# A metaformer kernel in which every job's place is read from a table, pooled sums are taken two blocks at a time, and the first tokens are loaded before the constants

## The chip, the cores and the metric

The kernel runs on one core of a Trainium2 chip. The metric is the device time of one execution in microseconds (us); lower is better. The engines are named as in the profile: PE (matrix multiply), ACT (scalar engine), DVE (vector engine), POOL (GpSimd, which here only issues gathered and scattered transfers) and SP (which issues the plain transfers).

## What is computed

For each of 32 images of 256 channels and 64x64 = 4096 tokens:

```python
x = x + conv(ln_c(x))        # conv: pooled mean over tokens -> w1 -> relu -> w2 -> sigmoid gives, per
                             # channel, a0,b0,a1,b1; the result is max(y*a0 + b0, y*a1 + b1)
t = tokens(x)                # 4096 tokens of 256 channels
z = ln_t(t)
weights = z @ wr + br        # one router weight per token
sel = the 2047 tokens with the largest weights
y = (gelu(z[sel] @ w1 + b1) @ w2 + b2) * weights[sel]     # 256 -> 1024 -> 256
out = t + z, and y added at the selected tokens
```

## The kernel before, in words

An image is worked on over four periods. A period belongs to one image b, whose feed-forward network (FFN) it runs; beside it the same period does the earlier stages of the next images (offset 1, 2 and 3 from b) and the last results of the image before (offset -1). A period has 32 steps. A step on PE is one first product (`first_product`, L608, six matmuls of 512 columns) and one second product (`second_product`, L620, six more, of the step three back). A product is done as three, of high and low parts of the operands. On ACT a step is the GELU of the first product (L721) and its rounding to the high part (L727); on DVE it is `low_half` (L979), the low part `g_lo`. The first product of step s needs the GELU of step s-2, the second product needs `g_lo`.

All other work is cut into jobs, each with a kind, an image offset and a chunk number k. The kinds named below are:

- LT loads an image's tokens, N1 takes their statistics (DVE, L824), N1M the moments and three Newton steps, NORM normalizes (ACT, L659, four instructions for a chunk of 512 tokens) and sums the normalized tokens over the image on PE (L514, into four strips of a bank), SUM and SE1 to SE4 make the channel coefficients from it.
- LX loads the image by channels. CV transposes a chunk on PE (L473), makes the branch on ACT (L676) and on DVE (L874), and adds it into X (L880). N2 transposes X back to tokens and multiplies it with the router's weights on PE (L473, L564), copies on ACT (L650, L653) and takes statistics on DVE (L831).
- N2M, of four parts, makes the moments of these statistics (Newton steps L772 to L774), the scales (L891 to L895) and the router's keys (`round_keys`, L800 to L816).
- TK is a round of the search for the smallest selected key, eight in all: DVE compares and counts (L911, L916), PE sums the counts over the partitions (L573), and the next round on DVE needs that sum. RANK1 and RANK2 turn the result into places of rows.
- ZS scales the tokens for the output (DVE L849 for chunks 0 to 3, ACT L708 for 4 to 7), DO writes them out, SC scatters the selected rows (POOL, L440, 32 indirect transfers for an image), RL loads 512 of the rows back, XN normalizes them (ACT, L686), XT transposes them to channels (PE L473, ACT L693, DVE L969), and YT turns the FFN's result back to tokens (ACT L701, PE L473, DVE L962) before FS adds it to the output (POOL, L452).

`plan()` puts each job on each engine at a place in half steps. A negative place lies in an earlier period: -31 is step 1 of the period before the image's own. Each engine runs its jobs strictly in the order of these places, and semaphores, not places, make it wait. So a job that waits holds up all that is behind it on that engine. The places come from a few numbers in `AT` (the first place of a kind and the distance from chunk to chunk), with fixed offsets between the engines of a job.

PE's results for ACT and DVE, apart from the two products, go to a ring of three PSUM banks (`aux_ps`). `bank_uses` lists the uses in PE's order; before PE writes a bank, `bank_of` waits until the use three back has been read. A CV, N2, XT, YT, NORM or RANK1 takes two uses, a TK takes one.

28 periods hold all five offsets. 27 of them are a loop of three at a time; the others are written out, as are those in which the pipeline fills and drains. The engines jump back at the end of each third period.

Of the kernel before, what the change touches and what calls it, by code (L numbers as in the profile page):

```python
# [16 lines left out]
LAG = 3  # L17
# [3 lines left out]
AUX = 3  # L21
TURN = 3
# [6 lines left out]
AT = dict(LT=-92.5, LTd=2, N1=-88, N1d=2, N1M=-72.5, NORM=-70.5, NORMd=1.5, SUM=-58, SE=-57.5,  # L29
          CV=-54, N2=-52.5, CVd=2.5, LX=-61, N2M=-33.5, TK=-31, TKd=1.4, ZS=-31.5, ZSd=1.5, RANK=-19.8,  # L30
          SC=-17.5, SCd=1.0)


def plan(chunks, fchunks, steps):

    slots = {e: [[] for _ in range(2 * steps)] for e in ("SP", "POOL", "PE", "ACT", "DVE")}

    def put(stage, k, **at):
        for engine, step in at.items():
            periods, slot = divmod(int(round(2 * step)), 2 * steps)  # L40
            slots[engine][slot].append((stage, -periods, k))

    hb = steps // fchunks
    for f in range(fchunks):
        t = hb * f
        put("RL", f, SP=t - 4 if f == 0 else t - 6)
        put("XN", f, ACT=t - 2.5)
        put("XT", f, PE=t - 1.5, ACT=t - 1.5, DVE=t - 1)
        put("YT", f, ACT=t + hb + LAG - 0.5, PE=t + hb + LAG + 0.5, DVE=t + hb + LAG + 1)
        put("FS", f, POOL=t + hb + LAG + 2)  # L50
    for k in range(chunks):
        t = AT["CV"] + AT["CVd"] * k
        put("LX", k, SP=AT["LX"] + AT["CVd"] * k)
        put("CV", k, PE=t, ACT=t, DVE=t + 0.5)
    for k in range(chunks):
        t = AT["N2"] + AT["CVd"] * k
        put("N2", k, PE=t, ACT=t, DVE=t + 0.5)
    put("LF", 0, PE=AT["N2"] + AT["CVd"] * chunks - 1)
    for i in range(4):
        put("N2M", i, DVE=AT["N2M"] + 0.5 * i)  # L60
    for r in range(8):
        t = AT["TK"] + AT["TKd"] * r
        put("TK", r, DVE=t, PE=t + 0.5)
    put("RANK1", 0, DVE=AT["RANK"], PE=AT["RANK"] + 0.5)
    for i in range(2):
        put("RANK2", i, DVE=AT["RANK"] + 1 + 0.5 * i)
    for k in range(chunks):
        t = AT["ZS"] + AT["ZSd"] * k
        put("ZS", k, **{"DVE" if k < chunks // 2 else "ACT": t})
        put("DO", k, SP=t + 2)  # L70
        put("SC", k, POOL=AT["SC"] + AT["SCd"] * k)
    for k in range(chunks):
        put("LT", k, SP=AT["LT"] + AT["LTd"] * k)
        put("N1", k, DVE=AT["N1"] + AT["N1d"] * k)
    for i in range(2):
        put("N1M", i, DVE=AT["N1M"] + 0.5 * i)
    for k in range(chunks):
        t = AT["NORM"] + AT["NORMd"] * k
        put("NORM", k, ACT=t)
    put("NORM", 0, PE=AT["SUM"])  # L80
    put("SUM", 0, DVE=AT["SUM"] + 0.5, PE=AT["SUM"] + 0.5)
    t = AT["SE"]
    put("SE1", 0, DVE=t, PE=t + 0.5, ACT=t + 0.5)
    put("SE2", 0, DVE=t + 1, PE=t + 1.5)
    put("SE3", 0, DVE=t + 2, ACT=t + 2)
    put("SE4", 0, DVE=t + 2.5)
    return slots


def bank_uses(plan_, steps, offsets):  # L90

    uses = []
    for slot in range(2 * steps):
        for job in plan_["PE"][slot]:
            if job[1] in offsets and job[0] in ("XT", "YT", "N2", "CV", "NORM", "RANK1"):
                uses += [job + (h,) for h in range(2)]
            elif job[1] in offsets and job[0] == "TK":
                uses.append(job + (0,))
# [3 lines left out]
def metaformer_kernel(nc, x, x_tokens, conv_w1, conv_b1, conv_w2, conv_b2, router_w, router_b, ffn_w1, ffn_b1,  # L102
# [21 lines left out]
    PLAN = plan(CHUNKS, FCHUNKS, STEPS)  # L124
# [5 lines left out]
    with ctx:  # L130
# [141 lines left out]
        TAIL = 8  # L272
# [33 lines left out]
        def run(eng, period):  # L306
# [749 lines left out]
```

## Time and profile before

| | us |
|---|---|
| median of 3 runs | 4460.35 (4459.35 to 4462.04) |
| the profiled execution's own time | 4460.69 |
| its span, first to last instruction | 4458.6 |
| PE busy | 4096.6 (92%) |
| DVE busy | 3418.2 (77%) |
| ACT busy | 3226.9 (72%) |
| POOL busy | 1608.6 (36%) |

The profile covers one execution. A matmul's record runs on while the next one has begun, so PE's busy share says little of how full it is; the start times do. An idle time is put down to the instruction whose semaphore came last.

### The profile page before, as it was taken

Reading aid. Unit: us, or ns where it says so; the run is one execution under the profiler, and the core shown is the slowest. Engines: PE = TensorE matmul, PEld = TensorE weight load, DVE = VectorE, ACT = ScalarE, POOL = GpSimd, SP = SyncE. Lnnn points to the kernel's source line nnn. Section 1 sums busy time; section 2 is a strip of 40 time slices with the busy share of each in tenths; the row PEclk is TensorE's granted clock in tenths of the full one; section 3 lists DMA queues with packets and bytes.
Section 4 is the critical chain, followed back from the end, with each engine's and each line's share of the span. In section 5 each row is a group of like instructions: output and inputs, shape, how many; then the busy total and the mean of one; then the engine's idle time right before and its main releaser. Section 6 shows DMA issues by size and latency. Waiting matters only on the chain.

```text
span 4458.6 us, 87381 instructions
## 1 busy us (share of the span) xinstructions
PE 4096.6 (92%) x25924; PEld 3303.9 (74%) x25924; DVE 3418.2 (77%) x9262; ACT 3226.9 (72%) x5954; POOL 1608.6 (36%) x1541
## 2 busy tenths in 40 slices
PE   3599999999999999999999999999999999999989
PEld 2477777777777777777777777777777777777777
DVE  5787778788778787777787778777878887778653
ACT  3577777767777777777777777767777777777755
POOL 0233234443334442334433244433344432344441
PEclk8699999999999999999999999999999999999999
DMA  4444443344433444443444444444434444434320
GB/s 136 143 151 160 148 135 130 129 157 160 146 130 130 136 156 160 137 139 125 142 155 160 133 136 134 140 153 157 138 126 136 149 152 157 137 127 135 114 99 30
DMA packets 436244, 615.02 MB, mean 138 GB/s; under 512 B 42689, under 2 KB 314755, under 8 KB 435741
## 3 DMA queue, kind: packets, MB, share of 16 engines
q1 hardware_dynamic: 362012, 473.43, 33.0%
q0 software_dynamic: 73728, 135.56, 8.6%
q8 instruction: 233, 3.82, 0.4%
q14 instruction: 271, 2.21, 0.2%
HBM read 339.15 MB, written 337.64 MB: 152 GB/s over the span
## 4 chain that ended last, share of the span: by engine, by line
PE 61%; DVE 17%; ACT 11%; issue 8%; POOL 1%; DMA 1%; DVEq 1%; SPq 0%; ACTq 0%; POOLq 0%
PE psum L608 23%; PE psum L620 20%; PE psum L473 10%; PE psum L514 3%; ACT un L686 3%; PE psum L564 2%; ACT T L659 2%; DVE above L911 2%; ACT g L721 2%; DVE stats L824 2%; DVE rows L962 2%; DVE g_lo L979 1%; ACT g_hi L727 1%; POOL x_table L440 1%; DVE branch L874 1%
## 5 line engine op out<-in xcount | busy, mean ns | idle before, releaser
L452 POOL DMA_INDIRECT out<-rows x512 | 538.8, 1052 | 2211.0 <-DVE rows L962 2013.1
L440 POOL DMA_INDIRECT x_table<-T,index x1024 | 1068.7, 1044 | 635.8 <-issue 615.4
L721 ACT ACTIVATE g<-psum,fb 128x512 f32<-128x512 f32 x1024 | 701.4, 685 | 809.6 <-PE psum L608 659.0
L608 PE MATMUL psum<-xs_hi,w_hi 128*128 128x512 f32 x2048 | 862.5, 421 | 7.7 <-issue 4.8
L620 PE MATMUL psum<-g_hi,w_hi 128*128 128x512 f32 x2048 | 852.4, 416 | 0.1
L608 PE MATMUL psum<-xs_lo,w_hi 128*128 128x512 f32 x2048 | 813.2, 397 | 0.0
L620 PE MATMUL psum<-g_hi,w_lo 128*128 128x512 f32 x2048 | 813.1, 397 | 0.0
L620 PE MATMUL psum<-g_lo,w_hi 128*128 128x512 f32 x2048 | 812.3, 397 | 0.0
L608 PE MATMUL psum<-xs_hi,w_lo 128*128 128x512 f32 x2048 | 809.6, 395 | 0.0
L979 DVE TENSOR_TENSOR g_lo<-g,g_hi 128x512 fp32r<-128x512 f32 x1024 | 691.2, 682 | 115.3 <-ACT g_hi L727 62.3
L727 ACT CAST g_hi<-g 128x512 fp32r<-128x512 f32 x1024 | 635.8, 621 | 18.2
L831 DVE BATCH_NORM_STATS2 stats<-T 128x6 f32<-128x256 f32 x1024 | 361.1, 414 | 236.3 <-ACT T L650 234.4
L659 ACT ACTIVATE T<-T,offset,rstd 128x256 f32<-128x256 f32 x1024 | 529.6, 593 | 0.0
L874 DVE SCALAR_TENSOR_TENSOR branch<-psum,coef,branch 128x512 f32<-128x512 f32 x512 | 364.9, 748 | 172.5 <-ACT branch L676 171.0
L620 PEld LDWEIGHTS psum<-g_hi,w_hi 128*128 128x128 f32 x2048 | 392.9, 192 | 117.9 <-issue 37.4
L608 PEld LDWEIGHTS psum<-xs_hi,w_hi 128*128 128x128 f32 x2048 | 392.0, 191 | 103.0 <-issue 22.8
L620 PEld LDWEIGHTS psum<-g_hi,w_lo 128*128 128x128 f32 x2048 | 392.4, 192 | 88.8
L608 PEld LDWEIGHTS psum<-xs_lo,w_hi 128*128 128x128 f32 x2048 | 390.0, 190 | 88.4
L620 PEld LDWEIGHTS psum<-g_lo,w_hi 128*128 128x128 f32 x2048 | 393.8, 192 | 72.3
L608 PEld LDWEIGHTS psum<-xs_hi,w_lo 128*128 128x128 f32 x2048 | 390.5, 191 | 63.8
L676 ACT ACTIVATE branch<-psum,coef 128x512 f32<-128x512 f32 x512 | 373.6, 775 | 49.7 <-PE psum L473 48.8
L824 DVE BATCH_NORM_STATS2 stats<-T 128x6 f32<-128x256 f32 x1024 | 357.5, 412 | 12.9 <-DMA T<-x_tokens 10.5
(119 smaller groups left out, 5509.1 us busy)
## 6 DMA issues: line engine op xcount, KB each, us to landing
T<-x_tokens SPq DMA_DIRECT2D x256, 512.0 KB, 5.1
X<-x SPq DMA_DIRECT2D x256, 512.0 KB, 4.4
out<-T SPq DMA_DIRECT2D x256, 512.0 KB, 3.4
rows<-x_table SPq DMA_DIRECT2D x128, 520.0 KB, 4.3
x_table<-T,index POOLq DMA_INDIRECT x1024
out<-rows POOLq DMA_INDIRECT x512, 2.7
T<-ffn_w SPq DMA_DIRECT2D x2, 1024.0 KB, 6.5
cw<-conv_w SPq DMA_DIRECT2D x2, 128.0 KB, 2.2
```

Source lines behind the costliest of these rows:

```text
L440: pool.indirect_dma_start(x_table[q], IndirectOffsetOnAxis(ap=index[:, j:j + 1], axis=0), T[q][:, j, :], None, bounds_check=CHOSEN - 1, oo ...
L452: pool.indirect_dma_start(out, IndirectOffsetOnAxis(ap=row_id, axis=0), rows[k][:, i, 0:C], None, bounds_check=ROWS - 1, oob_is_err=False) ...
L473: return nc.tensor.matmul(out, src, ident[:], is_transpose=True, skip_group_check=True, **flags)
L608: m = nc.tensor.matmul(bank[:], w[:, half, h * P:(h + 1) * P], v[f % 2][:, half, :], start=(n == 0), stop=(n == 5))
L620: m = nc.tensor.matmul(y_ps[half][:], w[:, h, half * P:(half + 1) * P], v[:], start=(h == 0 and n == 0), stop=(h == HB - 1 and n == 2))
L659: a = nc.scalar.activation(row, row, ACT.Identity, bias=offset1[:, j:j + 1], scale=rstd[0][:, j:j + 1])
L676: nc.scalar.activation(branch[h][:], p.bank(job, h)[:], ACT.Identity, bias=coef[:, h, 3:4], scale=coef[:, h, 2:3]).then_inc(s_branch, 1)
L721: nc.scalar.activation(fresh[:], h_ps[s % 2][:], ACT.Gelu_apprx_tanh, bias=fb1[:, h:h + 1]).then_inc(s_g, 1)
L727: nc.scalar.copy(g_hi[s % HI_RING][:], fresh[:]).then_inc(s_ghi, 1)
L824: ins = nc.vector.bn_stats(stats[0][:, j, :], T[q][:, j, 0:C])
L874: nc.vector.scalar_tensor_tensor(branch[h][:], p.bank(job, h)[:], coef[:, h, 0:1], branch[h][:], ALU.mult, ALU.max).then_inc(s_max, 1)
L979: nc.vector.tensor_tensor(g_lo[place(q, s, LO_RING)][:], g[place(q, s, G_RING)][:], g_hi[s % HI_RING][:].bitcast(F32), ALU.subtract).then_ ...
```

## The change

There are four edits.

1. `AT` becomes a table with an entry for each kind and engine, which lists a place for every chunk; `plan()` only files them. The distances between chunks and between the engines of a job are now free. Of its lines these are shown, with the place before as a comment:

```python
    ("N2M", "DVE"): (-34.5, -34, -32.5, -32.5),                       # -33.5, -33, -32.5, -32
    ("TK", "DVE"): (-32.5, -29.5, -28, -27, -27, -25, -24, -21),      # -31, -29.5, -28, -27, -25.5, ...
    ("ZS", "DVE"): (-31, -29.5, -26.5, -25.5),                        # -31.5, -30, -28.5, -27
    ("XT", "DVE"): (-1.5, 7, 15, 22.5),                               # -1, 7, 15, 23
    ("YT", "DVE"): (13, 20.5, 29, 37),                                # 12, 20, 28, 36
    ("CV", "PE"): (-55, -51.5, -48.5, -48, -47, -41.5, -40, -38.5),   # -54 and every 2.5 on
    ("N2", "PE"): (-52.5, -50, -47.5, -45, -42.5, -39, -37, -35),     # -52.5 and every 2.5 on
    ("YT", "PE"): (12, 20.5, 28, 36),                                 # 11.5, 19.5, 27.5, 35.5
    ("YT", "ACT"): (10, 17, 26, 34),                                  # 10.5, 18.5, 26.5, 34.5
    ("NORM", "ACT"): (-70.5, -69.5, -67, -65.5, -65.5, -63.5, -59.5, -59),  # -70.5 and every 1.5 on
    ("SC", "POOL"): (-18.5, -18.5, -18.5, -18.5, -18.5, -18.5, -12.5, -12.5),  # -17.5 and every 1 on
```

2. The pooled sums take two blocks of tokens in one matmul of 512 columns, and one bank, in place of one block of 256 columns and two banks. SUM on DVE is one copy in place of two.
3. RANK1 takes one bank for both of its results.
4. The eight token loads of image 0 are issued before the constants, and no longer at their LT places.

```diff
-                    for h in range(2):
-                        bank = bank_of(p, job, h)
-                        for c in range(CHUNKS // 2):
-                            chunk = CHUNKS // 2 * h + c
-                            pe.wait_ge(s_norm, CHUNKS * b + chunk + 1)
-                            for i in range(4):
-                                m = nc.tensor.matmul(bank[32 * i:32 * (i + 1), 0:C], ones_c[:],
-                                                     T[q][:, 4 * chunk + i, 0:C], start=(c == 0),
...
+                    bank = bank_of(p, job, 0)
+                    for n in range(BLOCKS // 2):
+                        if n % 2 == 0:
+                            pe.wait_ge(s_norm, CHUNKS * b + n // 2 + 1)
+                        i = n % 4
+                        m = nc.tensor.matmul(bank[32 * i:32 * (i + 1), :], ones_c[:],
+                                             T[q][:, 2 * n:2 * n + 2, 0:C], start=(n < 4),
...
-                    nc.tensor.matmul(bank_of(p, job, 0)[:, 0:2 * BLOCKS], tri[:], both, start=True, stop=True)
-                    nc.tensor.matmul(bank_of(p, job, 1)[:, 0:2 * BLOCKS], ones_b[:], both,
+                    bank = bank_of(p, job, 0)
+                    nc.tensor.matmul(bank[:, 0:2 * BLOCKS], tri[:], both, start=True, stop=True)
+                    nc.tensor.matmul(bank[:, 2 * BLOCKS:4 * BLOCKS], ones_b[:], both,
...
+            for k in range(CHUNKS):
+                load_tokens(0, 0, k)
             n = 0
             for dst, width in ((ident[:], P), (tri_f, P), (digits[:].rearrange("p k d -> p (k d)"), 4 * DIGITS),
```

What this does to the order is shown at three places; line numbers of the changed kernel are two or three higher.

The first is on DVE around XT of chunk 0, near the end of a period (steps 29 to 31). Before:

```order
L787 TENSOR_SCALAR rstd<-norm_tmp 128x32
L772 TENSOR_TENSOR norm_tmp<-rstd 128x32
L773 SCALAR_TENSOR_TENSOR norm_tmp<-norm_tmp 128x32
L774 SCALAR_TENSOR_TENSOR rstd<-norm_tmp,rstd 128x32
L969 TENSOR_TENSOR xs_lo<-psum,xs_hi 128x512 x2
L772 TENSOR_TENSOR norm_tmp<-rstd 128x32
```

After:

```order
L774 TENSOR_TENSOR norm_tmp<-rstd 128x32
L775 SCALAR_TENSOR_TENSOR norm_tmp<-norm_tmp 128x32
L776 SCALAR_TENSOR_TENSOR rstd<-norm_tmp,rstd 128x32
L982 TENSOR_TENSOR g_lo<-g,g_hi 128x512
L972 TENSOR_TENSOR xs_lo<-psum,xs_hi 128x512 x2
L982 TENSOR_TENSOR g_lo<-g,g_hi 128x512
L893 SCALAR_TENSOR_TENSOR z_offset<-mean,rstd 128x32
```

Two of the three Newton steps stood behind `xs_lo`; now all three stand ahead of it.

The second is on DVE a little later, from the last instructions of `round_keys` to the first count of TK. Before:

```order
L815 MEMSET base 128x1
L816 CAST digit_key<-tmp 128x32
L979 TENSOR_TENSOR g_lo<-g,g_hi 128x512
L849 TENSOR_SCALAR T<-T,z_scale,z_offset 128x256 x4
L911 SCALAR_TENSOR_TENSOR above<-digit_key,base,digits 128x480
L916 TENSOR_REDUCE count<-above 128x15
L979 TENSOR_TENSOR g_lo<-g,g_hi 128x512
```

After:

```order
L817 MEMSET base 128x1
L818 CAST digit_key<-tmp 128x32
L913 SCALAR_TENSOR_TENSOR above<-digit_key,base,digits 128x480
L918 TENSOR_REDUCE count<-above 128x15
L982 TENSOR_TENSOR g_lo<-g,g_hi 128x512
L851 TENSOR_SCALAR T<-T,z_scale,z_offset 128x256 x4
L982 TENSOR_TENSOR g_lo<-g,g_hi 128x512 x2
```

The count moved ahead of a `g_lo` and of the four instructions of ZS. It also moved across the end of the period, where every third time the loop jumps back: before, `round_keys` stood behind that end, now the count still stands ahead of it.

The third is on ACT at the same time, from the second `xs_hi` of XT to the GELU of step 0 of the next period (the row without tiles, L321 or L319, is the end of the loop's body). Before:

```order
L693 CAST xs_hi<-psum 128x512
L717 REGISTER_ALU
L721 ACTIVATE g<-psum,fb 128x512
L727 CAST g_hi<-g 128x512
L659 ACTIVATE T<-T,offset,rstd 128x256 x4
L321 ISA
L719 REGISTER_ALU
L721 ACTIVATE g<-psum,fb 128x512
```

After:

```order
L695 CAST xs_hi<-psum 128x512
L729 CAST g_hi<-g 128x512
L661 ACTIVATE T<-T,offset,rstd 128x256 x8
L719 REGISTER_ALU
L723 ACTIVATE g<-psum,fb 128x512
L729 CAST g_hi<-g 128x512
L319 ISA
L721 REGISTER_ALU
L723 ACTIVATE g<-psum,fb 128x512
```

Two chunks of NORM, eight instructions, now stand ahead of the GELU of step 31, where one stood behind it.

## Rows read from the trace of the kernel before

**Rows 1.** Page, part 1: busy time, share of the span, instructions.
```profile
PE 4096.6 (92%) x25924; PEld 3303.9 (74%) x25924; DVE 3418.2 (77%) x9262; ACT 3226.9 (72%) x5954; POOL 1608.6 (36%) x1541
```

**Rows 2.** Chain of work that ended last, longest pieces: start, us, what.
```profile
246.81 3.59 PE psum L514 x64
...
1986.66 3.59 PE psum L514 x64
...
2389.34 3.59 PE psum L514 x64
...
4131.26 3.59 PE psum L514 x64
```

**Rows 3.** Waits, three periods, 1986.66 to 2389.34: us, times, longest.
```profile
PE psum L573 <- DVE count L916: 13.0, 6, 5.7
...
PE psum L579 <- DVE branch L874: 3.6, 3, 1.2
...
PE psum L473 <- DVE rows L962: 2.2, 3, 0.7
PE psum L473 <- DVE xs_lo L969: 1.8, 3, 0.6
```

**Rows 4.** Timeline of PE at two period starts: start, us, [idle before].
```profile
2106.29 0.19 PE L573 MATMUL psum<-count,ones_b 128*128 128x15 bf16 x1 [5.72 <-DVE count L916]
...
2240.00 0.18 PE L573 MATMUL psum<-count,ones_b 128*128 128x15 bf16 x1 [3.11 <-DVE count L916]
```

**Rows 5.** Windows: stretch, us, busy of each engine, then PEclk, DMA.
```profile
2106.40:2111.50 5.10, 5.10 (x13) 4.10 (x13) 3.87 (x11) 2.33 (x4) 0.00 (x0) 0.52 1.01 313
2240.10:2244.50 4.40, 4.40 (x13) 3.48 (x13) 3.88 (x11) 2.34 (x4) 0.00 (x0) 0.61 1.00 317
2228.10:2230.90 2.80, 2.80 (x15) 2.18 (x13) 1.16 (x2) 2.77 (x7) 0.00 (x0) 1.00 0.00 0
```

**Rows 6.** Timeline of DVE around the same period starts.
```profile
2100.64 0.19 DVE L800 TENSOR_TENSOR tmp<-rstd,psum 128x32 f32<-128x32 f32 x1 [2.89 <-issue]
...
2229.74 1.29 DVE L969 TENSOR_TENSOR xs_lo<-psum,xs_hi 128x512 fp32r<-128x512 f32 x2 [2.45 <-ACT xs_hi L693]
2230.95 0.18 DVE L772 TENSOR_TENSOR norm_tmp<-rstd 128x32 f32<-128x32 f32 x1
...
2236.56 0.69 DVE L979 TENSOR_TENSOR g_lo<-g,g_hi 128x512 fp32r<-128x512 f32 x1 [0.26 <-DVE digit_key L816]
2237.17 1.38 DVE L849 TENSOR_SCALAR T<-T,z_scale,z_offset 128x256 f32<-128x256 f32 x4
```

**Rows 7.** Groups by form, three periods: count, busy us, mean ns, idle before.
```profile
L659 ACT ACTIVATE T<-T,offset,rstd 128x256 f32<-128x256 f32 x96 | 49.8, 594 | 0.0
...
L962 DVE SCALAR_TENSOR_TENSOR rows<-psum,rows 128x256 f32<-128x256 f32 x48 | 19.9, 477 | 5.6 <-PE psum L473 5.6
...
L916 DVE TENSOR_REDUCE count<-above 128x15 bf16<-128x480 bf16 x24 | 15.7, 656 | 0.8
```

**Rows 8.** Timeline of PE: the router's product and the pooled sums.
```profile
2160.54 0.64 PE L564 MATMUL psum<-X,rw_c 128*32 128x128 f32 x16
...
2256.20 3.66 PE L514 MATMUL psum<-T,ones_c 128*32 128x256 f32 x64
```

**Rows 9.** Chain of work, 0 to 60: start, us, what.
```profile
10.89 5.86 DMA x_table<-spare_row
16.77 0.40 SPq L357
...
22.80 8.80 DMA T<-x_tokens
```

**Rows 10.** Timeline, all engines, 0 to 60: the first statistics.
```profile
21.35 11.68 DVE L824 BATCH_NORM_STATS2 stats<-T 128x6 f32<-128x256 f32 x32 [10.52 <-DMA T<-x_tokens]
```

**Rows 11.** Chain of work, 60 to 240, two chunks of CV.
```profile
87.51 1.42 DVE X L880 x2
...
95.59 1.42 DVE X L880 x2
```

**Rows 12.** Waits of PE, 4000 to the end: us, times, longest.
```profile
PE psum L473 <- ACT un L686: 10.6, 1, 10.6
```

More of the change, by code:

```diff
@@ L26 @@
 EPS_T = 1e-5
[L29 to L34, printed above, removed]
+AT = {
[30 rows of a table added]
+    ("NORM", "ACT"): (-70.5, -69.5, -67, -65.5, -65.5, -63.5, -59.5, -59),
+    ("NORM", "PE"): (-58,),
+    ("SUM", "DVE"): (-58,),
+    ("SUM", "PE"): (-57.5,),
+    ("SE1", "DVE"): (-57.5,),
+    ("SE1", "PE"): (-57,),
+    ("SE1", "ACT"): (-56.5,),
+    ("SE2", "DVE"): (-57,),
+    ("SE2", "PE"): (-56,),
+    ("SE3", "DVE"): (-56.5,),
+    ("SE3", "ACT"): (-56.5,),
+    ("SE4", "DVE"): (-55.5,),
+}
@@ L36, in plan @@
+def plan(chunks, steps):
     slots = {e: [[] for _ in range(2 * steps)] for e in ("SP", "POOL", "PE", "ACT", "DVE")}
-    def put(stage, k, **at):
-        for engine, step in at.items():
-            periods, slot = divmod(int(round(2 * step)), 2 * steps)
+    for (stage, engine), at in AT.items():
+        first = chunks // 2 if (stage, engine) == ("ZS", "ACT") else 0
+        for k, step in enumerate(at, first):
+            periods, slot = divmod(int(2 * step), 2 * steps)
             slots[engine][slot].append((stage, -periods, k))
-    hb = steps // fchunks
@@ L44, in plan @@
[L44 to L57, printed above, removed]
@@ L58, in plan @@
-    put("LF", 0, PE=AT["N2"] + AT["CVd"] * chunks - 1)
-    for i in range(4):
[L60 to L84, printed above, removed]
@@ L85, in plan @@
-    put("SE3", 0, DVE=t + 2, ACT=t + 2)
-    put("SE4", 0, DVE=t + 2.5)
     return slots
@@ L94, in bank_uses @@
         for job in plan_["PE"][slot]:
-            if job[1] in offsets and job[0] in ("XT", "YT", "N2", "CV", "NORM", "RANK1"):
+            if job[1] in offsets and job[0] in ("XT", "YT", "N2", "CV"):
                 uses += [job + (h,) for h in range(2)]
-            elif job[1] in offsets and job[0] == "TK":
+            elif job[1] in offsets and job[0] in ("TK", "RANK1", "NORM"):
                 uses.append(job + (0,))
@@ L123, in metaformer_kernel @@
     assert IMAGES > 2 * AHEAD
-    PLAN = plan(CHUNKS, FCHUNKS, STEPS)
+    PLAN = plan(CHUNKS, STEPS)
     xT = x.rearrange("b (h p) t -> b p h t", p=P)
@@ L271, in metaformer_kernel @@
         block = ctx.enter_context(nc.Block())
-        TAIL = 8
+        TAIL = 12
         FIRST_FULL, N_FULL = 1, IMAGES - AHEAD - 1
@@ L313, in run @@
             full = Period(None, 0, FULL, tail, used)
-            assert full.tail() == tail and len(full.uses) % AUX == 0
+            assert full.tail() == tail and TURN % AUX == 0
             peeled = (N_FULL - 1) % TURN + 1
@@ L317, in run @@
                 period(Period(b, b % TURN, FULL, tail, used))
+                used += len(full.uses)
             b0 = FIRST_FULL + peeled
@@ L322, in run @@
                                 max_val=FIRST_FULL + N_FULL - 1)
-                    period(Period(b, (b0 + k) % TURN, FULL, tail, used))
+                    period(Period(b, (b0 + k) % TURN, FULL, tail, used + k * len(full.uses)))
             last = FIRST_FULL + N_FULL
@@ L381, in period @@
                         b, q = p.image(off)
+                        if kind == "LT" and type(b) is int and b == 0:
+                            continue
                         if kind == "LT":
@@ L840, in stage @@
                 elif kind == "SUM":
-                    for h in range(2):
-                        dve.wait_ge(s_part, 2 * b + h + 1)
-                        nc.vector.tensor_copy(sums[:, h, :], p.bank(("NORM", off, 0), h)[:, 0:C]).then_inc(s_sums, 1)
+                    dve.wait_ge(s_part, b + 1)
+                    nc.vector.tensor_copy(sums[:].rearrange("p n c -> p (n c)"),
+                                          p.bank(("NORM", off, 0))[:]).then_inc(s_sums, 1)
                 elif kind == "ZS":
@@ L923, in stage @@
                     dve.wait_ge(s_tot, (ROUNDS + 1) * (b + 1))
-                    ranks, totals = p.bank(("RANK1", off, 0)), p.bank(("RANK1", off, 0), 1)
+                    bank = p.bank(("RANK1", off, 0))
+                    ranks, totals = bank[:, 0:2 * BLOCKS], bank[:, 2 * BLOCKS:4 * BLOCKS]
                     for i in range(2):
```

11 lines of the change are left out of this document (5 added, 6 removed), and 20 rows, old and new, of the table AT.

## The prediction

> **What bounds the kernel now.** I read the page first. PE is busy 92% of the span, DVE 77% and ACT 72% [rows 1], so PE should set the time, and the question is how much of PE's time is waiting. The chain of waits gives the length of a period: the pooled sums L514 come once in each, at 246.81 in the first and at 4131.26 in the last that has them, 29 periods on, so a period takes (4131.26 - 246.81) / 29 = 133.95 us [rows 2]. Three periods of the loop, 1986.66 to 2389.34, take 402.68, or 134.2 each [rows 2].
>
> Then I took the list of waits over just those three periods. Of PE's waits the reader should see that they are few and repeat: L573 for the counts of TK 13.0 us, L579 (the second matmul of RANK1) for a bank that CV held 3.6, L473 for the banks of YT and XT 2.2 and 1.8 [rows 3]. That is 20.6 us, or 6.9 a period. The timeline shows what is in the 13.0: at the start of each period PE stands before L573, 3.11 us in an ordinary period and 5.72 where the loop has just jumped back [rows 4].
>
> Idle time isn't all that these cost. Twelve matmuls of a full step lie in 2.80 us [rows 5], so one takes 0.233 us, although its record is longer; the record of the last one before a wait hides part of the wait. I add 0.15 us for each of some 6.5 waits in a period, an estimate, 1.0 in all. And behind the long wait the granted clock falls: 0.52 and 0.61 over the next 5.10 and 4.40 us, against 1.00 in a stretch without waits [rows 5], that is, much of it is spent at 1.2 and not 2.4 GHz. Thirteen matmuls took 5.10 and 4.40 us there, at full rate 13 x 0.233 = 3.03; so 2.07 and 1.37 us are lost, in the mean of one loop end and two ordinary ones (2.07 + 2 x 1.37) / 3 = 1.6.
>
> A period thus holds 6.9 + 1.0 + 1.6 = 9.5 us that are not PE's work, and without any wait would be about 124.5.
>
> **The change part by part.** *The wait for the first count.* DVE makes that count late because it stood idle 2.45 us for ACT before `xs_lo` at 2229.74, and only then ran the last two Newton steps, from 2230.95 [rows 6]. The new order runs these (six short instructions, about 1.6 us up to the next `g_lo`) ahead of `xs_lo`, in that idle time. It also puts ZS (1.3 of the 1.38 us shown) and one `g_lo` (from 2236.56 to 2237.17, 0.6, and the 0.26 that it waited) behind the count [rows 6]. The count comes 1.6 + 1.3 + 0.6 + 0.3 = 3.8 us earlier, against a wait of 3.11 [rows 4]. At a loop end 2.89 us of the wait are the jump, which DVE made just before `round_keys` [rows 6]; now the count is ahead of it, so 6.7 us are won against 5.72 [rows 4]. I take both waits as gone and the clock as held, since L579 waits up to 1.2 us [rows 3] and no fall follows there. What is late next is that `g_lo`: PE needs it for the second product at step 2, about 3 us behind TK, which covers it in ordinary periods and barely at a loop end.
>
> *The smaller waits.* RANK1's second bank is no longer asked for, and its one bank was last YT's, not CV's: 1.2 a period goes. N2 of chunk 0 comes ahead of YT, so its banks are no longer those of TK and YT: 0.7. XT of chunk 3 stands half a step ahead of CV of chunk 5, with a second product (1.4) between, more than the 0.6 waited there. TK's third round comes before YT on DVE, which takes the rest of L573's waits [rows 3].
>
> *What comes instead.* DVE's fourth count has YT and a `g_lo` between it and the third: 4 x 0.477 + 0.6 + 0.4 + about 2 x 0.656 = 4.2 us [rows 6, 7], and PE has one first and one second product there, 2.8 [rows 5]. If the third count came just in time, PE waits up to 1.4. On ACT two chunks of NORM precede the GELU of step 31: 8 x 0.594 = 4.8 nominal, after `xs_hi` and a rounding; with these about 6.5, and PE has four products or 5.6 until it needs that GELU, so 0 to 0.9 [rows 5, 7]. CV of chunks 2, 3 and 4 follow close, each 2.8 on DVE, and N2 of chunk 2 asks for their banks: 0 to 1. I take 1.5 a period for all of it, between 0 and 3.3, because I went through the new order with these durations and found each of them within half a microsecond of being covered.
>
> *The pooled sums.* 16 matmuls of 512 columns in place of 32 of 256. The trace has 64 records in 3.66 us, 57 ns each at 256 columns, and the router's product 16 in 0.64, 40 ns each at 128 [rows 8]. Per column it is at worst proportional: 32 x 114 ns = 3.66, nothing won. On the line through both points 512 columns take 91 ns: 2.9, so 0.7 won. I take 0.25, nearer to nothing, because the row that is changed is the wider one. SUM's copy on DVE hides beside the second product. The Trainium skill, page "TensorE: Matmul & The Clock Gate", section "Back-to-back issue gap", gives a matmul a fixed 2.5 ns beside its columns; by it, 32 records fewer would give 0.08 us a period, some 2 us in all and not 7. No run here has shown 512 columns in a strip yet.
>
> So a period loses 9.5 - 1.5 + 0.25 = 8.25, call it 8.3, and takes 125.7. Times 29: 241 us.
>
> *The start.* The loads of image 0 were issued from 16.77, behind constants and the rows of zeros, and the last landed at 31.6 (22.80 + 8.80) [rows 9], 14.8 after the first issue. Issued at 0.75 they land by 15.6, but the constants, of which DVE waits, queue behind them and land at about 16; then the 11.68 us of statistics [rows 10] run without gaps and end at 28.4 in place of 33.1. The zero rows, 5.86 after issue [rows 9], land by 24 and hold nobody. 5 us won; between 0 (if the constants come much later than the tokens) and 6.
>
> *The filling of the pipeline.* For image 0 each chunk of CV takes 8.1 us (87.51 to 95.59 [rows 11]), because transposes, branch and N2 take turns. In the new order CV of chunks 3, 4, 6 and 7 don't stand behind N2 of the chunk before; their cycle is DVE's own work and a branch, about 3.6, 4.5 saved on each, 18 in all. I take 14, as chunk 4 still needs banks of N2. The first period's wait for TK goes too, 6 (at least the 5.72 of [rows 4], as no second product covers it). 20, between 5 and 25.
>
> *The end.* PE waits 10.6 us for the last image's rows [rows 12], which wait for POOL's scatter. SC now stands in one block ahead of FS of chunk 1: 6 us, between 0 and 10.6; and the waits of period 30 give 3.
>
> *Placed at nothing:* later DO transfers (SP never waits for a step, and FS waits for DO a whole period later), 32 scatters in a row (they end some 8 us before XN wants the rows), the fewer uses of the ring.
>
> Sum: 241 + 5 + 20 + 9 = 275. From the profiled 4460.7 (span 4458.6 and 2.1 around it; the median is 4460.35, 0.3 lower) that gives 4185. One within 0.2%, about 9 us, couldn't be told from no change.
>
> **The rivals.**
>
> *New waits eat a third (0.14).* As above, but 5 us a period come back: ACT is then 2 us behind at the period's end, the GELU of step 31 comes late, and RANK2 with two chunks of N1 on DVE hold up `xs_lo` of chunk 2, whose bank CV wants. For it: nominal durations add up to that, and both engines would be at 80 to 85% of the shorter period [rows 1]. Against: records of a busy engine overlap, so nominal durations are too long. 29 x 3.5 = 101 more: 4286.
>
> *Nothing comes instead (0.12).* Residual 0: 29 x 1.5 = 44 less: 4141; with the 0.7 of the pooled sums 4128.
>
> *The scatter sets the pace (0.02).* If POOL's 32 transfers, RL and XN were a chain that already fills a period, only start and end would move: 4430 to 4455. For it: the 10.6 us at the end [rows 12]. Against: PE shows no such wait in three periods [rows 3]. Half of this case I count as no change.
>
> *Slower: ACT waits at the head of its queue (0.04).* In the new table five ACT jobs stand ahead of the half step in which PE makes their input: YT of chunk 1 at step 17, whose last product PE makes at step 18, XT 1, SE3, CV 6 and N2 7. While ACT waits, its GELUs wait too, and PE needs them two steps on. If each held ACT a full step (2 x 1.4 = 2.8) and none were made up, 14 us a period: 4185 + 29 x 14 = 4591. It decides from 275 / 29 = 9.5 us a period, 1.9 for each place. Against: two steps of room are 5.6 us, and ACT is idle a quarter of the time [rows 1]. The Trainium skill, same page, section "Architectural detail", calls ACT and DVE strictly first in, first out; the trace agrees in that DVE's 2.45 us before `xs_lo` held the Newton steps, which needed nothing from ACT [rows 6].
>
> **How the numbers follow.** The forecast has 0.68, with a range of its own of 4145 to 4235 (residual 0 to 3 a period, filling and end at their bounds). With the rivals on both sides 4120 to 4290 holds at least 8 in 10. Faster 0.95, the same 0.01, slower 0.04.
>
> **What would show it.** L573's waits should fall from 13.0 us in three periods to under 4, with none above 1.5, and the granted clock should stay 1.00 over the starts of periods; L579's waits vanish; the pooled sums come 126 us apart; statistics of image 0 end near 28; the pooled sums of 246.81 [rows 2] come near 222. Wrong would be: a wait over 3 us left in each period, with the clock falling behind it; ACT idle for PE products while PE waits for GELUs; a period above 130.

## The result, and the profile after

The changed kernel takes 4168.56 us (median of 4 runs, 4167.15 to 4170.78) against 4460.1 before: a ratio of 0.9346, 95% interval 0.933 to 0.9362. The forecast was 4185, in a range of 4120 to 4290.

The page of the changed kernel (busy time; granted clock in 40 slices; shares of the chain of waits):

```profile
PE 4012.1 (96%) x24900; PEld 3209.9 (77%) x24900; DVE 3404.3 (82%) x9230; ACT 3201.2 (77%) x5954; POOL 1572.9 (38%) x1541
...
PEclk8699999999999999999999999999999999999999
...
PE 86%; ACT 6%; DVE 4%; issue 3%; POOL 1%; SPq 0%; DMA 0%; POOLq 0%; DVEq 0%; ACTq 0%
```

The chain that ended last runs through PE for 86% of the span. DVE and ACT do almost the same work as before [rows 1] in a span 293 us shorter, so their shares rise; PE's own busy time falls by 84 us, with the same products to make.

The pooled sums once more give the period. The chain of work (start, us, what):

```profile
232.58 4.52 PE psum L515 x32
...
1728.59 3.90 PE psum L515 x32
...
3848.40 4.15 PE psum L515 x32
```

(3848.40 - 232.58) / 29 = 124.68 us a period, where it was 133.95 [rows 2]. So of the 293 us by which the span shrank (4458.6 to 4165.6) 29 x 9.27 = 268.8 lie in the periods, 246.81 - 232.58 = 14.2 ahead of them, and the rest, 10, behind them.

PE's waits in three periods, 1728.59 to 2102.94 (us, times, longest), answer to [rows 3]:

```profile
PE psum L574 <- DVE count L918: 0.6, 1, 0.6
PE psum L610 <- ACT g L723: 0.4, 2, 0.2
PE psum L610 <- issue: 0.3, 1, 0.3
PE psum L622 <- ACT un L703: 0.2, 1, 0.2
```

They add up to 1.5 us. The list of the kernel before has two small rows that [rows 3] leaves out, so it adds up to 21.7:

```profile
PE psum L473 <- DVE count L916: 0.9, 3, 0.3
PE psum L608 <- issue: 0.2, 1, 0.2
```

The windows of the same three periods, then of each (us; busy of PE, PEld, DVE, ACT, POOL; granted clock; DMA):

```profile
1728.59:2102.94 374.35, 372.71 (x2339) 298.79 (x2342) 318.23 (x865) 299.04 (x559) 147.19 (x145) 1.00 0.47 153
1728.59:1852.67 124.08, 124.01 (x783) 99.63 (x786) 105.94 (x289) 99.71 (x187) 49.09 (x49) 1.00 0.47 154
1852.67:1979.00 126.33, 124.86 (x783) 99.52 (x783) 106.21 (x289) 100.26 (x188) 49.12 (x49) 1.00 0.47 152
1979.00:2102.90 123.90, 123.81 (x783) 99.60 (x783) 106.03 (x289) 99.04 (x186) 48.93 (x49) 1.00 0.47 154
```

The three periods of [rows 3] in the kernel before, in the same form:

```profile
1986.66:2389.34 402.68, 380.49 (x2434) 307.02 (x2438) 319.21 (x868) 301.27 (x559) 150.60 (x144) 0.98 0.44 143
```

The clock is 1.00 all through, so the 0.52 and 0.61 of [rows 5] are gone too. The middle period holds the loop's jump and is 2.3 us longer than its neighbours: that is what the jump still costs. Without idle time a period would take 372.71 / 3 = 124.2, where I had estimated 124.5.

### The profile page after: what moved, and what is told of

Read it like the earlier page. It is cut to its first block, busy times and chain, and to the rows that moved or that the text cites. A ratio compares the mean times of both kernels' runs of the same rounds, so it can differ in the third digit from the quotient of the medians.

```text
span 4165.6 us, 85204 instructions
## 1 busy us (share of the span) xinstructions
PE 4012.1 (96%) x24900; PEld 3209.9 (77%) x24900; DVE 3404.3 (82%) x9230; ACT 3201.2 (77%) x5954; POOL 1572.9 (38%) x1541
## 4 chain that ended last, share of the span: by engine, by line
PE 86%; ACT 6%; DVE 4%; issue 3%; POOL 1%; SPq 0%; DMA 0%; POOLq 0%; DVEq 0%; ACTq 0%
PE psum L610 31%; PE psum L622 31%; PE psum L475 15%; ACT T L661 4%; PE psum L565 3%; PE psum L515 3%; POOL x_table L442 1%; ACT g L723 1%; PE psum L503 1%; PE psum L526 1%; DVE stats L826 1%; ACT g_hi L729 0%; DVE g_lo L982 0%; DVE above L913 0%; DVE T L851 0%
## 5 line engine op out<-in xcount | busy, mean ns | idle before, releaser
L442 POOL DMA_INDIRECT x_table<-T,index x1024 | 1039.6, 1015 | 560.1 <-issue 557.1
L610 PE MATMUL psum<-xs_hi,w_hi 128*128 128x512 f32 x2048 | 850.9, 415 | 14.7 <-DVE xs_lo L972 5.7
L610 PE MATMUL psum<-xs_lo,w_hi 128*128 128x512 f32 x2048 | 803.2, 392 | 0.0
L610 PE MATMUL psum<-xs_hi,w_lo 128*128 128x512 f32 x2048 | 801.2, 391 | 0.0
L622 PE MATMUL psum<-g_hi,w_lo 128*128 128x512 f32 x2048 | 801.1, 391 | 0.0
L622 PE MATMUL psum<-g_lo,w_hi 128*128 128x512 f32 x2048 | 799.8, 391 | 0.0
L678 ACT ACTIVATE branch<-psum,coef 128x512 f32<-128x512 f32 x512 | 371.3, 775 | 227.3 <-PE psum L475 176.5
L833 DVE BATCH_NORM_STATS2 stats<-T 128x6 f32<-128x256 f32 x1024 | 358.4, 412 | 145.4 <-ACT T L652 145.3
L882 DVE SCALAR_TENSOR_TENSOR X<-branch,coef,X 128x512 f32<-128x512 f32 x512 | 359.6, 743 | 0.0
```

Of the source, the lines that this page charges most:

```text
L442: pool.indirect_dma_start(x_table[q], IndirectOffsetOnAxis(ap=index[:, j:j + 1], axis=0), T[q][:, j, :], None, bounds_check=CHOSEN - 1, oo ...
L610: m = nc.tensor.matmul(bank[:], w[:, half, h * P:(h + 1) * P], v[f % 2][:, half, :], start=(n == 0), stop=(n == 5))
L622: m = nc.tensor.matmul(y_ps[half][:], w[:, h, half * P:(half + 1) * P], v[:], start=(h == 0 and n == 0), stop=(h == HB - 1 and n == 2))
L678: nc.scalar.activation(branch[h][:], p.bank(job, h)[:], ACT.Identity, bias=coef[:, h, 3:4], scale=coef[:, h, 2:3]).then_inc(s_branch, 1)
L882: nc.vector.scalar_tensor_tensor(at, branch[h][:], coef[:, h, 1:2], at, ALU.add, ALU.add).then_inc(s_x2, 1)
```

## The experiments

Twelve kernels ran, each against the kernel before on the same chip; the labels are the headings. A period is always worked out as above, from the first and the last pooled sums of the chain of work.

### table_only

The kernel before with the new table and its `plan()`; pooled sums and RANK1 keep two banks, the tokens their place.

```diff
-AT = dict(LT=-92.5, LTd=2, N1=-88, N1d=2, N1M=-72.5, NORM=-70.5, NORMd=1.5, SUM=-58, SE=-57.5,
+AT = {
...
-PLAN = plan(CHUNKS, FCHUNKS, STEPS)
+PLAN = plan(CHUNKS, STEPS)
```

> The new table of places alone on the kernel before: pooled sums and RANK1 with two banks each, tokens of image 0 loaded after the constants. Theory (the order of the jobs is all of the gain in a period): a period of 124.7 to 125.2 us, total 4168 to 4185. Rival (the banks carry part of it): RANK1's wait of 1.2 us for CV's bank comes back, 1.3 a period, about 40 in all, total near 4210.

4170.45 us (4170.06 to 4170.69), ratio 0.9352 (0.9336 to 0.9367), and a period of 124.69. The table alone makes 290 of the 292 us. Its period is that of the changed kernel to 0.01 us, so the forms with one bank add nothing to it on balance (for what may stand behind that balance, see consts_norm7). The 1.9 us between the medians are less than the ranges tell apart; in the traces the first pooled sums start 2.4 us apart (234.91 and 232.51), which is about what the earlier statistics of image 0 gave (below).

### banks_only

The other part by itself: pooled sums of 512 columns and one bank, RANK1 in one bank, at the old places, tokens at their old place.

> The pooled sums of 512 columns with one bank and RANK1 with one bank, in the old places, tokens after the constants. Theory: the wait of 1.2 us before L579 vanishes and is a true loss of PE, so about 1.3 x 29 = 38 us less than before, 4420. Rival: it is absorbed by the wait for the first count of TK, which grows by as much, and the time stays within 9 us of 4460.

4421.54 us (4413.82 to 4425.08), ratio 0.9909 (0.9893 to 0.9926): 39 less. PE's waits in the stretch of [rows 3]:

```profile
PE psum L574 <- DVE count L918: 12.8, 6, 5.7
PE psum L475 <- DVE rows L965: 2.2, 3, 0.7
PE psum L475 <- DVE xs_lo L972: 1.9, 3, 0.6
```

L579's 3.6 us are gone and nothing came for them: 1.2 a period, as its step says. So the same edit is worth 39 us in the old order and nothing in the new one: table_only, with two banks, has no wait for CV's `branch` at RANK1 either. The parts of this change don't add.

### count_early

The kernel before, and only the first term of the prediction: N2M and the first count of TK go ahead of XT and ZS on DVE.

```diff
-        put("N2M", i, DVE=AT["N2M"] + 0.5 * i)
+        put("N2M", i, DVE=(-33.5, -33.5, -32.5, -32.5)[i])
...
-        put("TK", r, DVE=t, PE=t + 0.5)
+        put("TK", r, DVE=t if r else -32.5, PE=t + 0.5)
```

> The kernel before with three places changed, all on DVE: the last Newton steps (N2M 1) ahead of XT of chunk 0, round_keys (N2M 3) and the first count of TK half a step before the period's end, ahead of g_lo and ZS. Theory: the waits of 3.11 and 5.72 us at the start of a period vanish and the clock stays at 1.00 there; 4.0 + 0.15 + 1.6 = 5.7 a period, 29 x 5.7 = 166 less, total 4285 to 4305. Rival (DVE has no room, the wait moves to the next rounds of TK or to a g_lo): half of that or less, above 4375.

4369.84 us (4367.35 to 4371.57), ratio 0.9798 (0.9782 to 0.9815). 90 us and not 166, between its two readings. PE's waits and its timeline in the stretch of [rows 3]:

```profile
PE psum L573 <- DVE count L916: 7.0, 6, 2.9
PE psum L579 <- DVE branch L874: 3.6, 3, 1.2
PE psum L473 <- DVE rows L962: 2.2, 3, 0.7
```

```profile
2070.01 0.18 PE L573 MATMUL psum<-count,ones_b 128*128 128x15 bf16 x1 [2.86 <-DVE count L916]
```

The waits of [rows 4] are gone, and the granted clock is 1.00 over the three periods, behind the 2.86 too (2070 to 2078). But the second round of TK waits in their place, 2.86 behind the jump and 1.46 and 1.60 otherwise. The gain per period is 90 / 29 = 3.1: all waits of PE together fell from 21.7 to 16.7 in three periods, 1.7 each. The other 1.4 is near what the prediction gave to the clock, 1.6; this run doesn't show by itself that it is the clock's.

### count_early2

The second round of TK half a step later on PE, and ZS of chunk 1 behind it on DVE.

```diff
-        put("TK", r, DVE=t if r else -32.5, PE=t + 0.5)
+        put("TK", r, DVE=t if r else -32.5, PE=t + (1 if r == 1 else 0.5))
...
-        t = AT["ZS"] + AT["ZSd"] * k
+        t = AT["ZS"] + AT["ZSd"] * k + (0.5 if k == 1 else 0)
```

> As count_early, and in addition the second ZS chunk on DVE and the second round of TK on PE half a step later (ZS 1 then stands behind the second count). count_early still showed waits of 1.5 to 2.9 us, now before the second round. Theory (each round of TK has its own little room, and ZS 1 in front of the second count used it up): these waits fall to 0.4 or less, 1.6 to 2.0 a period, about 50 less than count_early's 4370, so 4310 to 4325. Rival (PE simply gets ahead of DVE by as much as it can, and the wait moves on to the third round): within 15 us of 4370.

A miss: 4395.83 us (4395.25 to 4399.91), ratio 0.9857 (0.984 to 0.9873), 26 slower than count_early. Waits of PE, its timeline, and its windows:

```profile
PE psum L573 <- DVE count L916: 5.6, 3, 1.9
...
PE psum L620 <- ACT un L701: 3.5, 3, 2.1
```

```profile
2214.03 0.50 PE L620 MATMUL psum<-g_hi,w_hi 128*128 128x512 f32 x1 [0.65 <-ACT un L701]
2221.31 0.18 PE L573 MATMUL psum<-count,ones_b 128*128 128x15 bf16 x1 [1.88 <-DVE count L916]
```

```profile
2091.00:2095.00 4.00, 4.00 (x19) 3.17 (x19) 3.90 (x11) 2.36 (x5) 2.93 (x3) 1.00 0.87 315
2222.00:2226.00 4.00, 4.00 (x13) 2.88 (x12) 3.68 (x9) 2.70 (x5) 2.56 (x3) 0.59 0.81 287
```

The second round's wait is gone, and the third round waits 1.9 in every period; the first second product of a slice also waits until ACT has copied the finished slice before it out of its bank (`un`, YT's job on ACT), which I had not named at all. All waits together are 19.9 in three periods, against 16.7 in count_early. The clock now falls to 0.59 behind waits of 0.65 and 1.88, though not behind the 1.86 at 2090.82, nor in the third period behind 0.79 and 1.87 (1.00 from 2353.60 to 2358.00).

### count_banks_yt

count_early2, the forms with one bank, and all of YT half a step later on PE and DVE.

```diff
-        put("YT", f, ACT=t + hb + LAG - 0.5, PE=t + hb + LAG + 0.5, DVE=t + hb + LAG + 1)
+        put("YT", f, ACT=t + hb + LAG - 0.5, PE=t + hb + LAG + 1, DVE=t + hb + LAG + 1.5)
```

> count_early2 with the one-bank forms of RANK1 and of the pooled sums, and YT half a step later on PE and DVE, so that N2 of chunk 0 stands ahead of YT. All other places are the old ones. Theory (waits of one period add up): 1.3 for RANK1 and 1.4 for N2's banks a period less, 80 in all, 4235 to 4245. Rival: one of them was hidden behind the other, 4260 or more.

A miss: 4393.67 us (4391.84 to 4394.34), ratio 0.9853 (0.9837 to 0.9869), 2 less than count_early2. PE's waits in the same stretch:

```profile
PE psum L475 <- DVE rows L965: 7.8, 7, 1.5
PE psum L622 <- ACT un L703: 3.4, 3, 2.1
PE psum L574 <- DVE count L918: 3.2, 6, 0.8
...
```

PE waits less for the counts, but `rows`, which frees YT's banks for the transposes of others, now comes later, and those wait for it seven times.

### turn_only

count_early2, with slice 3 of YT behind the third count, as in the new table; slices 0 to 2 stay.

```diff
-        put("YT", f, ACT=t + hb + LAG - 0.5, PE=t + hb + LAG + 0.5, DVE=t + hb + LAG + 1)
+        put("YT", f, ACT=(10.5, 18.5, 26.5, 34)[f], PE=(11.5, 19.5, 27.5, 36)[f], DVE=(12, 20, 28, 37)[f])
```

> The kernel of count_early2 (two banks for the pooled sums and counts), with one more set of places changed: the last transposed slice YT of an image (slice 3) stands on ACT, PE and DVE after the third bisection count of the next image instead of before it (ACT 34, PE 36, DVE 37), as it does in the new table. Chain theory: what is left in count_early2 at a period's head (L573 waits of 1.9 and the second product's wait of 2.1 for ACT's YT eviction) is one chain, count, YT, next count, so that turning it removes both: PE waits per period fall from about 5 to under 2, period about 128.5, time 4300 to 4330. Rival, that the order of NORM and CV on ACT is needed as well: the wait only moves to another product of the same stretch, and the time stays at 4360 to 4396.

4365.12 us (4364.89 to 4368.1), ratio 0.9786 (0.9771 to 0.9801): 31 less than count_early2, which is (131.83 - 130.76) x 29 by their periods, but far from 4300 to 4330: it lies in the second reading's 4360 to 4396. Waits of PE and the window of one ordinary period:

```profile
PE psum L573 <- DVE count L916: 4.9, 6, 0.9
PE psum L579 <- DVE branch L874: 3.6, 3, 1.2
PE psum L473 <- DVE rows L962: 2.2, 3, 0.7
...
PE psum L620 <- ACT un L701: 1.4, 1, 1.4
```

```profile
2080.91:2210.88 129.97, 125.31 (x815) 100.96 (x818) 106.21 (x290) 100.11 (x186) 51.23 (x49) 1.00 0.45 147
```

Turning it helped: no wait for a count is over 0.9 now, and ACT's copy holds PE once in three periods. What stays is six waits of 0.3 to 1.2 us, spread over a period: 129.97 - 125.31 = 4.66 us of idle time at full clock. PE's busy time is 125.31 against 123.81 in the changed kernel at the same clock. The 32 records more of the old pooled sums don't make this, as table_only has them too and is busy for 123.75 and 123.87 us in its periods without a jump. I put the 1.5 us down to waits that records hide, by estimate 0.25 for each of the six.

### turn_places

turn_only, the forms with one bank, and YT of slice 0 later: half a step on PE (11.5 to 12) and, as in the new table, a whole one on DVE (12 to 13).

> The kernel of turn_only with the one-bank forms of pooled sums and counts (banks_only's part), and YT of slice 0 half a step later on PE and DVE so that chunk 0 of N2 goes ahead of it. Chain theory: turn_only's time less the 3.6 us wait for the pooled sums of each of 29 periods, less what banks_only gave (39 us): 4220 to 4290. If the parts only work together (the rest of the table, NORM and CV on ACT, is what makes room), it gives under 20 us against turn_only and stays above 4340.

The second reading hit: 4361.03 us (4357.35 to 4362.43), ratio 0.9776 (0.9761 to 0.9791), 4 less than turn_only. PE's waits, one wait for `rows` in its timeline, and windows behind this wait in four periods one after another (it is 1.53, 1.53, 1.50 and 1.52):

```profile
PE psum L574 <- DVE count L918: 5.0, 6, 0.9
PE psum L475 <- DVE rows L965: 4.6, 3, 1.5
...
```

```profile
2105.18 0.66 PE L475 MATMUL psum<-ident,T 128*128 128x128 f32 x4 [1.53 <-DVE rows L965]
```

```profile
1974.00:1978.00 4.00, 3.90 (x19) 3.26 (x20) 3.60 (x12) 2.76 (x5) 2.56 (x3) 1.00 0.21 76
2106.00:2110.00 4.00, 3.95 (x13) 3.15 (x14) 3.60 (x12) 2.13 (x4) 2.61 (x3) 0.62 0.23 80
2236.80:2240.80 4.00, 3.84 (x18) 3.23 (x19) 3.64 (x12) 2.76 (x5) 2.50 (x3) 1.00 0.21 75
2366.00:2370.00 4.00, 3.81 (x11) 3.08 (x12) 3.67 (x12) 1.50 (x3) 2.46 (x3) 0.57 0.20 72
```

RANK1's wait is gone (it was 3.6), and the wait for `rows` has grown by 2.4; in two of the four periods the clock fell behind it. One explanation is that PE, which no longer stops at RANK1, comes earlier to a bank that isn't free earlier; the other is that YT of slice 0 moved. The record speaks for the move of YT: in banks_only, with the same banks and YT in its old place, the waits for `rows` stayed at 2.2, and here the wait has gone from N2's transposes to those of CV (`ident,T`) just ahead of RANK1, where turn_only has none for `rows`.

### count_late

The other direction: the changed kernel with the three old places on DVE.

```diff
-    ("N2M", "DVE"): (-34.5, -34, -32.5, -32.5),
-    ("TK", "DVE"): (-32.5, -29.5, -28, -27, -27, -25, -24, -21),
+    ("N2M", "DVE"): (-33.5, -33, -32.5, -32),
+    ("TK", "DVE"): (-31, -29.5, -28, -27, -27, -25, -24, -21),
...
-    ("ZS", "DVE"): (-31, -29.5, -26.5, -25.5),
+    ("ZS", "DVE"): (-31.5, -29.5, -26.5, -25.5),
```

> The changed kernel with the places of N2M, of the first TK and of the first ZS on DVE set back to the old ones, all else new. Theory: the count comes 3.8 us later than in the changed kernel, 6.7 at a loop end; with about 1.5 us of room that is a wait of 2.3 and 5.2, mean 3.3, and a fallen clock behind it, 1.3: 4.6 a period, total near 4300. Rival (the gain lies in the rest of the table): below 4200.

4348.13 us (4346.76 to 4350.81), ratio 0.9749 (0.9733 to 0.9765): 180 more than the changed kernel, so in the new order these places are worth twice what the similar ones of count_early are worth in the old one. Waits of PE over three periods, and windows behind two of them:

```profile
PE psum L574 <- DVE count L918: 13.8, 3, 6.3
```

```profile
2049.20:2053.00 3.80, 3.73 (x10) 2.95 (x11) 3.70 (x11) 0.65 (x1) 0.00 (x0) 0.50 1.02 303
2179.40:2183.00 3.60, 3.58 (x10) 2.84 (x11) 3.50 (x10) 0.69 (x1) 0.00 (x0) 0.60 1.02 301
```

One wait a period, of 3.75 or 6.30, and the clock falls behind it in all three periods (0.60 again in the third), as in [rows 4, 5]. The time is 48 more than the 4300 that I expected, because I had given the count 1.5 us of room: the waits are about as long as the count is late by the prediction (3.8, and 6.7 at a loop end), so it had 0 to 0.4. The first and last pooled sums start at 236.33 and 4024.05, so a period takes 130.61, 5.9 more than in the changed kernel. Of these 13.8 / 3 = 4.6 are idle; the other 1.3 is near the 1.6 that the prediction gave to the clock.

### scatter_old

The changed kernel with the old places of SC and FS on POOL.

```diff
-    ("FS", "POOL"): (13.5, 23.5, 28.5, 28.5),
+    ("FS", "POOL"): (13, 21, 29, 37,),
...
-    ("SC", "POOL"): (-18.5, -18.5, -18.5, -18.5, -18.5, -18.5, -12.5, -12.5),
+    ("SC", "POOL"): (-17.5, -16.5, -15.5, -14.5, -13.5, -12.5, -11.5, -10.5,),
```

> The changed kernel, with the places of the scatter (SC and FS on GpSimd) of the kernel before. The prediction's step says that the earlier, even places are worth 6 us once, at the end, where PE's wait for the last rows was 10.6 us and is now 3.8, and nothing in the periods: 4173 to 4176. Rival, that the scatter sets the pace in the periods too: PE waits for rows in each period come back at 0.5 us or more, 4185 or above. Rival, that the shorter wait at the end comes from the other places alone: 4168 to 4169.

4173.71 us (4172.55 to 4173.87), ratio 0.9356 (0.9342 to 0.9371), 5.2 more, and the last of PE's long waits (3800 to the end) is

```profile
PE psum L475 <- ACT un L688: 9.0, 1, 9.0
```

where the changed kernel has

```profile
PE psum L475 <- ACT un L688: 3.8, 1, 3.8
```

5.2 us again, and once: the pooled sums are as far apart as in the changed kernel, (3848.90 - 232.67) / 29 = 124.70.

### consts_first and act_tokens

Two other starts of the changed kernel. consts_first issues the tokens behind the constants, still ahead of the weights and the rows of zeros:

```diff
-            for k in range(CHUNKS):
-                load_tokens(0, 0, k)
             n = 0
...
+            for k in range(CHUNKS):
+                load_tokens(0, 0, k)
             sp.dma_start(w1_raw, ffn_w1.rearrange("(h p) m -> p h m", p=P)).then_inc(s_wload, DMA)
```

> The changed kernel with the token loads of image 0 behind the constants and ahead of the weights and the rows of zeros. Theory (what delays the first statistics is first the constants behind the tokens, at 18.8 us, then DVE's 10.6 us): constants land at 9, the tokens at about 22.5, the statistics follow the loads and end near 24.5 in place of 31.0; 5 to 7 us less, 4162 to 4164. Rival (the rows of zeros now land so late that ACT's first NORM waits for them): 4168 or more.

act_tokens issues them from ACT's queue instead.

> The changed kernel with the token loads of image 0 issued by ACT at the very start, beside the constants from SP. Theory (half of the delay of the constants is SP's issue time, 7.2 us for the eight loads): tokens land by 16, constants by 12, statistics end near 24; 6 to 8 us less, 4161 to 4163. Rival (both queues share the 16 DMA engines, so the constants wait for the tokens anyway): 4167 to 4170.

consts_first: 4163.44 us (4163.08 to 4165.52), 5 less than the changed kernel, ratio 0.9338 (0.9322 to 0.9353). act_tokens: 4166.76 (4166.21 to 4167.58), ratio 0.9343, a miss, and next to the 4167 to 4170 of its second reading. The first statistics and what comes before them, in the changed kernel (DVE and SP's queue):

```profile
18.75 0.11 DVE L757 MEMSET rw_c<- 128x62 f32 x1 [17.47 <-DMA fb<-ffn_b]
20.37 10.55 DVE L826 BATCH_NORM_STATS2 stats<-T 128x6 f32<-128x256 f32 x32
```

```profile
0.75 7.18 SPq L355 DMA_DIRECT2D T<-x_tokens  x8
```

In consts_first (DVE), and on the chain of work in act_tokens:

```profile
12.12 3.29 DVE L826 BATCH_NORM_STATS2 stats<-T 128x6 f32<-128x256 f32 x9 [1.29 <-DMA T<-x_tokens]
```

```profile
8.11 6.87 DMA fb<-ffn_b
...
16.66 10.57 DVE stats L827 x32
```

SP needs 7.18 us to issue the eight loads, and the constants behind them land at 18.7. With the constants first, the statistics begin at 12.12. In act_tokens the last constant takes 6.87 us to land, with the tokens in flight beside it. In the kernel before, with none of the tokens in flight, it took 1.78 (a piece of that kernel's chain of work). So the statistics begin at 16.66.

### consts_norm7

consts_first, with the last chunk of NORM half a step earlier on ACT.

```diff
-    ("NORM", "ACT"): (-70.5, -69.5, -67, -65.5, -65.5, -63.5, -59.5, -59),
+    ("NORM", "ACT"): (-70.5, -69.5, -67, -65.5, -65.5, -63.5, -59.5, -59.5),
```

> consts_first with chunk 7 of NORM half a step earlier on ACT, so that the eighth chunk of bf16-free normalised tokens is written before PE comes to the last group of pooled sums. If the 0.3 us by which the pooled sums are late for ACT in most periods is all that it costs: 0.3 x 19 to 29 = 6 to 9 us less, 4155 to 4158. Rival, that ACT's next instruction (which is now half a step later) takes it back: 4162 to 4168.

4156.2 us (5 runs, 4155.17 to 4156.89), ratio 0.9318 (0.9305 to 0.9331): the fastest of all, 12 less than the changed kernel. PE's weight loads in the changed kernel show why:

```profile
1853.06 0.13 PEld L515 LDWEIGHTS psum<-T,ones_c 128*32 128x32 f32 x4 [0.30 <-ACT T L661]
...
1855.51 0.14 PEld L515 LDWEIGHTS psum<-T,ones_c 128*32 128x32 f32 x4 [0.19 <-ACT T L661]
```

The last group of pooled sums waits for ACT's last NORM. In the changed kernel's chain of work the sums take 3.87 to 3.91 in about two periods of three, and 4.15 in the last. In that of consts_norm7 they take 3.57 or 3.58 in all but the first; its first and last:

```profile
226.24 3.96 PE psum L515 x32
...
3836.30 3.58 PE psum L515 x32
```

(3836.30 - 226.24) / 29 = 124.48, against 124.72 in consts_first: 0.23 x 29 = 7, as measured. So the forms with one bank and this place together give 0.2 a period against table_only's 124.69. Whether the place alone would give it, with two banks, wasn't run.

## Why the prediction was right, step by step

**Mechanism.** It was right that PE's time was lost in waits for DVE's order. Of the 134.2 us of a period in the stretch of [rows 3], 10.0 were not PE's work (402.68 / 3 - 372.71 / 3), where I had 9.5. PE was idle for (402.68 - 380.49) / 3 = 7.4 of them, against 6.9: I had left out the two small rows of the list, 1.1 in three periods. The other (380.49 - 372.71) / 3 = 2.6 is busy time, as the 1.0 for hidden waits and the 1.6 for the clock together; how it splits isn't shown, and by the 0.25 of turn_only it would be nearer to 1.6 and 1.0. With the idle time the floor of a period came out at 124.2 and not 124.5. count_late shows the main term by itself: undoing three rows of places costs 180 of the 292 us.

**What comes instead.** This was the term that was mis-sized: 1.5 a period, measured 1.5 / 3 = 0.5. With the floor, 0.3 too high, and less the 0.25 of the pooled sums, that is the difference of the periods, 9.27 against 8.3, 28 us. I had added nominal durations of DVE and ACT and found each spot "within half a microsecond of being covered"; nearly all of them were.

**The first count.** I gave it 3.8 us of gain against a wait of 3.11, and took both waits as gone. They are, but in the old order a wait of 1.5 to 2.9 us then stands before the second round (count_early), then before the third (count_early2). As an item by itself the step is worth 90 us; the rest of its price came only with other places of the table. That the terms could be summed was an assumption that I didn't state, and it fails: the edits made alone gave 39 (banks) and 90 (count), in series 99 (turn_places), and the table whole 290.

**The smaller waits.** They are gone, each of them. But turn_only and turn_places show that they can't be had one at a time either: there 4.9 to 5.4 us of them stay in each period. Which places of CV, N2, NORM and YT take them away I haven't isolated. The old spacing of CV and N2 in the new table wasn't tried.

**The pooled sums.** Wrong: 0.25 forecast, nothing measured. From the first sum to the start of the product behind it, 64 records of 256 columns take 3.59 us (1981.21 to 1984.80 in table_only) and 32 of 512 take 3.58 (1843.53 to 1847.11 in consts_norm7), 0.056 and 0.112 each: proportional to the columns, the bound that I called the worst. In the changed kernel a wait of 0.3 for NORM stands inside them in most periods. The Trainium skill, page "TensorE: Matmul & The Clock Gate", section "Back-to-back issue gap", gives a fixed 2.5 ns a matmul, by which 32 records fewer would give 0.08 us, an estimate. The traces don't agree: it is 0.01.

**The start.** 5 us forecast, 2.1 measured: the statistics end at 20.37 + 10.55 = 30.9 in place of 33.0 [rows 10]. The tokens landed early enough; the step that failed is that the constants "queue behind them and land at about 16". They landed at 18.7: SP was busy with the eight loads until 7.93, 0.9 us for each, and issued the last constant only at 15.91. consts_first turned this round and got 5 us on top.

**The filling of the pipeline.** 14.2 ahead of the first period, where start and filling together had 25. Image 0's last chunk of X is written at 104.38 and not 119.71 (two earlier chunks of this row are in [rows 11]), 15.3 earlier: 2.1 from the start and 13.2 from the order of CV, which I had put at 14. Up to the first pooled sums 1.1 is lost again. The first period's wait for TK, which I had priced at 6, wasn't there: that wait was 2.2 before and 0.6 now. And the first period's first product now waits 4.5 us for `xs_lo`, in place of 1.6.

**The end.** 9 forecast, 10 measured. The scatter's part was given as 6; 10.6 [rows 12] fell to 3.8, and scatter_old puts 5.2 of it down to the places on POOL.

**The sum.** The periods gave 28 us more than forecast, start and filling 11 less, the end 1 more. That errors of opposite sign left 4185 only 16 us from the measured time is luck.

**The rivals.** "Nothing comes instead" (4141) is nearer in its residual (0, measured 0.5) than the forecast (1.5); the time lies between the two and nearer to the forecast, by the luck of the last paragraph. "New waits eat a third" (5 us a period) came with 0.5. "The scatter sets the pace" didn't show. Of "ACT waits at the head of its queue" a part did: ACT waits longer for CV's transposes (L678, 17.3 us in three periods, where L676 had 4.0). But it cost nothing to speak of, as PE waits 0.4 us for GELUs in three periods.

## What to carry to other kernels

When waits of 0.3 to 3 us stand one behind another in a fixed order of three engines, price them as a set: much of what one edit removed came back before the next job, and the parts paid 39, 90 and 99 us where the whole table paid 290. Which smaller set of places would have paid as much wasn't run. Undoing one item in the finished order shows what it holds up, which was here twice what it gave in the old one (180 against 90). Look at issue time as well as landing time when loads are moved ahead of others: eight loads cost 7 us of SP's queue, and what DVE waited for stood behind them.

## What the runs showed of the hardware

The granted clock doesn't follow the length of the last wait alone. At a period's start it fell behind waits of 3.11 to 6.30 [rows 4, 5] (count_late) and stayed at 1.00 behind one of 2.86 (count_early), but elsewhere it fell to 0.59 behind 0.65 and 1.88 (count_early2), over the next 4 us, mostly 1.2 and not 2.4 GHz; behind 2.07 and 1.86 in the period before, and 0.79 and 1.87 in the period after, it stayed at 1.00. In turn_places one and the same wait, of 1.50 to 1.53 at the same place, is followed by 1.00, 0.62, 1.00 and 0.57 in four periods one after another. What tells these cases apart no run here shows, so a price for the clock can be read from a trace after the fact, but not from the length of a wait.

Waits seem to cost PE more than their idle time: a period with six of them has 1.5 us more of busy time (turn_only against the changed kernel and table_only, all at full clock), by estimate 0.25 each, where I had estimated 0.15.

The loop's jump still costs 2.3 us every third period in the changed kernel, which has only 1.5 us of waits in three periods.
